# Two cross-partition maxima moved from TensorE and VectorE to GpSimd's partition reduce

## The chip, the cores and the metric

The kernel runs on one core of one Trainium2 chip. The metric is device microseconds (us) of one execution; the kernel before has a median of 211.69 us over 3 runs (211.41 to 211.85). PE is TensorE's matmul, PEld its weight load, DVE VectorE, ACT ScalarE, POOL GpSimd, SP SyncE. "L1290" is line 1290 of the kernel before.

## The reference

Input x has 2 x 512 tokens of 128 features. Four residual steps are added to it, each after a layernorm and scaled by a tanh gate: a differential cross-attention over 77 context tokens; a mixture of 8 experts of width 512; a cross-attention of 16 heads; and a gated feed-forward of width 352 with simulated 8-bit quantization. The change lies in the last:

```python
def _act_fake_quant(x, clip_factor):
    scale = jax.nn.sigmoid(clip_factor) * jnp.max(jnp.abs(x)) / QMAX
    return jnp.clip(_ste_round(x / scale), -QMAX - 1.0, QMAX) * scale
xq = _act_fake_quant(x, clip_x[0])
gate = jnp.einsum('bsh,ih->bsi', xq, _weight_fake_quant(w_gate))
up = jnp.einsum('bsh,ih->bsi', xq, _weight_fake_quant(w_up))
h = _act_fake_quant(jax.nn.silu(gate) * up, clip_down[0])
return jnp.einsum('bsi,hi->bsh', h, _weight_fake_quant(w_down))
```

Both calls need one number, the largest absolute value of a whole tensor. So nothing after either of them can start before the last element ahead of it is known.

## The kernel before

Tokens lie on the 128 partitions in 8 tiles of 128. Each engine has its own instruction list, written by hand in program order; semaphores order the lists against each other. `step` adds to an engine's own counter and `after(n)` waits for it. The expert phase, in the middle, keeps PE and DVE busy; the quantized feed-forward is the last stage and a chain of dependent steps.

The first maximum. DVE writes normalised tiles 2 to 7 to `xn` and reduces each partition's row to `xmx[:, 0:1]` (L1278). Later come tiles 0 and 1: POOL computes their `rstd` by a power (`inv_root(0, 10)`, L367), DVE normalises them (L1016) and reduces them to `xmx[:, 1:2]` (L1290). PE multiplies each column, broadcast over 128 columns, by the identity (`spread`), which puts all 128 partitions' values on every partition, in PSUM; the second product signals `xmxa_ready`. DVE reduces the 256 values of each partition (L1293), multiplies by `sig127` (L1294) and takes the reciprocal (L1295). DVE (L1298) and ACT (L661) then scale `xn`, PE transposes it (L688), DVE rounds it to `qT` (L1305, L1306), and PE multiplies by the gate and up weights, with Silu on ACT (L668).

The second maximum. DVE multiplies each of six parts of `hq` (L1322; half 0 and half 1 of the tokens, three tiles of the width) and reduces it (L1313), then reduces the six columns to `hmxr` (L1328). PE spreads it, DVE reduces 128 values (L1330), multiplies (L1331) and takes the reciprocal `shi` (L1332). Six parts are now scaled: part 0 by DVE (L1350), parts 1, 2, 3 and 5 by ACT (L677), part 4 (`HQ_POOL`) by POOL (L467). DVE rounds each part in order (L1356) and clips the one before it (L1344). PE's down product for half 0 waits for three clipped parts, for half 1 for all six. DVE scales (L1364) and adds (L1369) each half, and DMAs store it.

POOL's list around the change is: the power of L367 for n = 8, 9 and 10, then L467, and nothing after it.
Of the kernel before, what the change touches and what calls it, by code (L numbers as in the profile page):

```python
# [10 lines left out]
ALU = mybir.AluOpType  # L11
ACT = mybir.ActivationFunctionType
AX = mybir.AxisListType.X

P = 128
# [48 lines left out]
def build(nc, x, early, late, mask, l1w_in, ffnw_in, experts, out):  # L65
    st = ExitStack()
    with st:
        def sb(name, shape, dt=F32):
            return st.enter_context(nc.sbuf_tensor(name, shape, dt))

        def sem(name):
            return st.enter_context(nc.semaphore(name))

        ps = st.enter_context(nc.psum_tensor("ps", [P, 8, 512], F32))
# [3 lines left out]
        ident = sb("ident", [P, P])  # L78
# [15 lines left out]
        sig127 = sb("sig127", [P, 2])  # L94
# [9 lines left out]
        xn = sb("xn", [P, NTILE, D])  # L104
# [77 lines left out]
        sdg = sb("sdg", [P, D])  # L182
        sdgs = sb("sdgs", [P, D])
        xmx = sb("xmx", [P, 2])
        xmxa = sb("xmxa", [P, 1])
        sx = sb("sx", [P, 1])
        sxi = sb("sxi", [P, 1])
        qT = sb("qT", [P, T], BF16)
# [4 lines left out]
        hmxr = sb("hmxr", [P, 1])  # L193
        hmxa = sb("hmxa", [P, 1])
# [20 lines left out]
        s = {n: sem(n) for n in names}  # L215
# [34 lines left out]
        VOU = [(b, j0, nj) for b in range(B) for j0, nj in ((0, 4), (4, 4), (8, 2))]  # L250
        VOB = [0, 1]
        GUB = 2
        XMB, HMB = 6, 0
        HQ_DVE, HQ_POOL = 0, 4

# [97 lines left out]
        def _(eng):  # L354
# [8 lines left out]
            def inv_root(c, n):  # L363

                t0, nt = CH_T0[c], CH_NT[c]
                eng.wait_ge(s["ve_ready"], n)
                eng.tensor_tensor(rstd[:, t0:t0 + nt], ve[:, t0:t0 + nt], mhalf[:, t0:t0 + nt], ALU.pow).then_inc(  # L367
                    s["rstd_ready"], 1)
# [91 lines left out]
            inv_root(1, 8)  # L460
            inv_root(2, 9)
            inv_root(0, 10)

            eng.wait_ge(s["shi_ready"], 1)
            half, it = divmod(HQ_POOL, IT)
# [219 lines left out]
        def _(eng):  # L685
# [4 lines left out]
            def mm(dst, lhsT, rhs, start=True, stop=True):  # L690
                return eng.matmul(dst, lhsT, rhs, start=start, stop=stop)  # L691
# [254 lines left out]
                last.then_inc(s["pv1_ready"], 1)  # L946

            def spread(dst, col):

                return mm(dst, col.broadcast_to([P, P]), ident[:])

            eng.wait_ge(s["wgu_evac"], 1)
            eng.wait_ge(s["wq_evac"], 1)
            eng.wait_ge(s["sd_evac"], 1)
            eng.wait_ge(s["x3_ready"], B)

            eng.wait_ge(s["xmx_ready"], 1)
            spread(ps[:, XMB, 0:P], xmx[:, 0:1])
            eng.wait_ge(s["xmx_ready"], 2)  # L960
            spread(ps[:, XMB, P:2 * P], xmx[:, 1:2]).then_inc(s["xmxa_ready"], 1)
            for half in range(2):
                eng.wait_ge(s["qf_d" if half == 0 else "qf_a"], 1)
                for j in range(4):
# [2 lines left out]
            for u in range(2 * IT):  # L967
# [5 lines left out]
                for n in range(2):  # L973
                    last = mm(ps[0:rows, 2 * (u % 3) + GUB + n, :], wguT[:, n, it, 0:rows], qT[:, half * 512:(half + 1) * 512])
                last.then_inc(s["gu_ready"], 1)
            eng.wait_ge(s["hmx_ready"], 1)
            spread(ps[:, HMB, 0:P], hmxr[:]).then_inc(s["hmxa_ready"], 1)
            for half in range(2):
                eng.wait_ge(s["hqb_ready"], IT * (half + 1))
                for t in range(4 * half, 4 * half + 4):  # L980
# [8 lines left out]
        def _(eng):  # L989
            steps = [0]  # L990

            def step(ins):

                steps[0] += 1
                ins.then_inc(s["dve_step"], 1)
                return steps[0]

            def after(n):
                eng.wait_ge(s["dve_step"], n)
# [12 lines left out]
            def normalise(c, n):  # L1012

                eng.wait_ge(s["rstd_ready"], n)
                for j in range(CH_T0[c], CH_T0[c] + CH_NT[c]):
                    last = eng.tensor_scalar(xn[:, j, :], xs[:, j, :], mv[:, j, 0:1], rstd[:, j:j + 1],  # L1016
                                             ALU.subtract, ALU.mult)
                return last
# [252 lines left out]
            for c in (1, 2):  # L1271
# [3 lines left out]
            pt_copy_d(copy).then_inc(s["pt_evac_d"], 1)  # L1275
            normalise(1, 8)
            after(step(normalise(2, 9)))
            eng.tensor_reduce(xmx[:, 0:1], xn[:, 2:8, :], mybir.AxisListType.XY, ALU.max, apply_absolute_value=True).then_inc(  # L1278
                s["xmx_ready"], 1)
            after(x2b)  # L1280
            for b in range(B):
                eng.wait_ge(s["pv1_ready"], b + 1)
# [4 lines left out]
            after(step(normalise(0, 10)))  # L1287

            eng.tensor_reduce(xmx[:, 1:2], xn[:, 0:2, :], mybir.AxisListType.XY, ALU.max, apply_absolute_value=True).then_inc(  # L1290
                s["xmx_ready"], 1)
            eng.wait_ge(s["xmxa_ready"], 1)
            after(step(eng.tensor_reduce(xmxa[:], ps[:, XMB, 0:2 * P], AX, ALU.max)))  # L1293
            after(step(eng.tensor_tensor(sx[:], xmxa[:], sig127[:, 0:1], ALU.mult)))  # L1294
            eng.reciprocal(sxi[:], sx[:]).then_inc(s["sxi_ready"], 1)  # L1295
            eng.wait_ge(s["sxi_ready"], 1)

# [29 lines left out]
            after(n)  # L1327
            eng.tensor_reduce(hmxr[:], hmx[:], AX, ALU.max).then_inc(s["hmx_ready"], 1)  # L1328
            eng.wait_ge(s["hmxa_ready"], 1)
            after(step(eng.tensor_reduce(hmxa[:], ps[:, HMB, 0:P], AX, ALU.max)))  # L1330
            after(step(eng.tensor_tensor(sh[:], hmxa[:], sig127[:, 1:2], ALU.mult)))  # L1331
            eng.reciprocal(shi[:], sh[:]).then_inc(s["shi_ready"], 1)  # L1332
            eng.wait_ge(s["sd_evac"], 1)
# [87 lines left out]
```

## Time and profile before

| | us |
|---|---|
| median of the runs | 211.69 |
| the profiled execution, whole | 211.69 |
| its span, first to last record | 209.9 |
| busy PE, PEld | 164.4, 123.1 |
| busy DVE, ACT, POOL | 178.1, 98.1, 81.6 |

The span is the stretch that the records cover; 1.8 us of the execution lie around it. Busy time sums an engine's own instructions; in a stage that is one chain, it tells little, and the start and end of single instructions tell how long each link takes.

### The profile page before, as it was taken

To read this page: it belongs to the slowest core of one execution; us is meant where nothing else is said; L and a number is where in the kernel's file an instruction comes from. 1 tells how busy PE (TensorE), PEld (TensorE's weight loads), DVE (VectorE), ACT (ScalarE), POOL (GpSimd) and SP (SyncE) were. 2 spreads that over 40 slices of the span, in tenths; PEclk is the share of its full clock that TensorE was granted. 3 is DMA by queue.
4 is the path that set the end of the run, shared out by engine and by line. 5 is a ranking of instruction groups with operands and counts; after the bars stand their busy time and mean duration, and the time that the engine had idled before them with its cause. 6 is when DMAs were issued, how large, how long until landed. Compare 5 with 4: busy or idle time off the path is not lost.

```text
span 209.9 us, 2691 instructions
## 1 busy us (share of the span) xinstructions
PE 164.4 (78%) x759; PEld 123.1 (59%) x759; DVE 178.1 (85%) x355; ACT 98.1 (47%) x234; POOL 81.6 (39%) x81
## 2 busy tenths in 40 slices
PE   1789985799899979798998897989978859659132
PEld 1587863788676656565665575656655538532021
DVE  1957669668999999999999999999785999767895
ACT  2368426354372472454544634445227877036140
POOL 2600538322346274582463834826941054100010
PEclk9969975599999999999999999999999997976655
DMA  6990000500006050500502202011000000000003
GB/s 171 387 363 3 3 0 8 192 0 3 0 6 200 25 175 2 180 25 0 200 0 93 107 0 100 2 54 46 0 0 2 0 3 0 0 0 0 0 0 100
DMA packets 5354, 12.85 MB, mean 61 GB/s; under 512 B 600, under 2 KB 2776, under 8 KB 5088
## 3 DMA queue, kind: packets, MB, share of 16 engines
q1 hardware_dynamic: 4944, 12.53, 17.2%
q10 hardware_dynamic: 400, 0.20, 0.3%
q8 instruction: 4, 0.07, 0.1%
q14 instruction: 6, 0.05, 0.1%
HBM read 12.17 MB, written 0.56 MB: 61 GB/s over the span
## 4 chain that ended last, share of the span: by engine, by line
DVE 24%; issue 24%; PE 20%; POOL 19%; ACT 9%; DMA 2%; POOLq 0%; SPq 0%; DVEq 0%; ACTq 0%
PE ps L691 16%; POOL hlo L434 9%; DVE xn L1016 4%; POOL w1lo L387 4%; PE ps L688 4%; DVE hhi L1158 4%; POOL w2lo L392 3%; ACT PR L634 3%; POOL wqf L427 2%; DVE hmx L1313 2%; DVE l1w L1322 2%; ACT h L578 2%; DMA xs<-in_x 2%; DVE stats L1005 1%; DVE PR L1252 1%
## 5 line engine op out<-in xcount | busy, mean ns | idle before, releaser
L578 ACT ACTIVATE h<-ps,b1cur 128x512 f32<-128x512 f32 x64 | 42.9, 689 | 51.5 <-DVE b1cur L1145 18.9
L434 POOL TENSOR_TENSOR hlo<-h,hhi 128x512 fp32r<-128x512 f32 x24 | 32.7, 1362 | 57.6 <-DVE hhi L1158 57.6
L1161 DVE TENSOR_TENSOR hlo<-h,hhi 128x512 fp32r<-128x512 f32 x40 | 46.1, 1152 | 1.4
L1158 DVE CAST hhi<-h 128x512 fp32r<-128x512 f32 x64 | 33.1, 534 | 2.5 <-ACT h L578 2.4
L691 PE MATMUL ps<-hhi,w2hi 128*128 128x512 f32 x64 | 27.6, 431 | 8.6 <-POOL hlo L434 7.7
L691 PE MATMUL ps<-xhi,w1hi 128*128 128x512 f32 x64 | 26.3, 411 | 2.0 <-POOL w1lo L387 2.0
L691 PE MATMUL ps<-xlo,w1hi 128*128 128x512 f32 x64 | 25.4, 398 | 0.0
L691 PE MATMUL ps<-xhi,w1lo 128*128 128x512 f32 x64 | 25.4, 397 | 0.0
L691 PE MATMUL ps<-hhi,w2lo 128*128 128x512 f32 x64 | 25.3, 395 | 0.0
L691 PE MATMUL ps<-hlo,w2hi 128*128 128x512 f32 x64 | 25.2, 394 | 0.0
L691 PEld LDWEIGHTS ps<-hhi,w2hi 128*128 128x128 f32 x64 | 12.0, 187 | 19.7 <-POOL hlo L434 13.5
L691 PEld LDWEIGHTS ps<-xhi,w1hi 128*128 128x128 f32 x64 | 12.3, 192 | 6.8 <-issue 4.2
L367 POOL TENSOR_TENSOR rstd<-ve,mhalf 128x3 f32<-128x3 f32 (+1 forms) x10 | 8.1, 807 | 15.6 <-DVE ve L1010 15.6
L691 PEld LDWEIGHTS ps<-xhi,w1lo 128*128 128x128 f32 x64 | 12.2, 190 | 2.9
L691 PEld LDWEIGHTS ps<-hhi,w2lo 128*128 128x128 f32 x64 | 12.0, 188 | 2.9
L691 PEld LDWEIGHTS ps<-xlo,w1hi 128*128 128x128 f32 x64 | 12.2, 190 | 2.5
L691 PEld LDWEIGHTS ps<-hlo,w2hi 128*128 128x128 f32 x64 | 12.0, 188 | 1.8
L387 POOL TENSOR_TENSOR w1lo<-raw,w1hi 128x512 fp32r<-128x512 f32 x8 | 12.5, 1568 | 0.0
L1016 DVE TENSOR_SCALAR xn<-xs,mv,rstd 128x128 f32<-128x128 f32 x26 | 11.8, 516 | 0.8 <-POOL rstd L367 0.8
L1201 DVE TENSOR_TENSOR acc<-acc,ytmp 128x512 f32<-128x512 f32 x12 | 11.4, 952 | 0.4
L691 PE MATMUL ps<-kv1T,l1w 64*128 64x154 f32 x64 | 11.5, 333 | 0.3 <-ACT kv1T L524 0.3
L688 PE MATMUL ps<-ident,xn 128*128 128x128 f32 x26 | 6.1, 365 | 7.0 <-DVE xn L1016 5.6
(176 smaller groups left out, 290.8 us busy)
## 6 DMA issues: line engine op xcount, KB each, us to landing
raw<-in_experts SPq DMA_DIRECT2D x8, 512.0 KB, 4.8
G<-gates_dram SPq DMA_DIRECT2D x8, 512.0 KB, 3.8
l1w<-in_l1w SPq DMA_DIRECT2D x2, 1024.0 KB, 7.8
wf_raw<-in_ffnw SPq DMA_DIRECT2D x1, 560.0 KB, 10.3
xs<-in_x SPq DMA_DIRECT2D x2, 192.0 KB, 3.5
early_sb<-in_early SPq DMA_DIRECT2D x1, 333.0 KB, 3.3
out<-xs SPq DMA_DIRECT2D x2, 128.0 KB, 1.8
late_sb<-in_late SPq DMA_DIRECT2D x1, 223.0 KB, 4.0
```

The lines of the kernel that those rows point to most:

```text
L367: eng.tensor_tensor(rstd[:, t0:t0 + nt], ve[:, t0:t0 + nt], mhalf[:, t0:t0 + nt], ALU.pow).then_inc(s["rstd_ready"], 1)
L387: eng.tensor_tensor(w1lo[:, slot, :], raw[:, slot, 0:F], w1hi[:, slot, :].bitcast(F32), ALU.subtract).then_inc(s["w1_split"], 1)
L392: eng.tensor_tensor(w2lo[:, slot, :], raw[:, slot, F:], w2hi[:, slot, :].bitcast(F32), ALU.subtract).then_inc(s["w2_split"], 1)
L434: eng.tensor_tensor(hlo[:, hs, :], h32[:, hs, :], hhi[:, hs, :].bitcast(F32), ALU.subtract).then_inc(s["lo_pool"], 1)
L578: eng.activation(h32[:, hs, :], ps[:, hs, :], ACT.Relu, bias=b1cur[:, slot, ft:ft + 1]).then_inc(s["h32_ready"], 1)
L634: last = eng.activation(PR[:, 0, h * S:(h + 1) * S], SC[:, 0, h, :], ACT.Exp, bias=nmx1[:, 0, h:h + 1], accum_out=se1[:, 0, h:h + 1])
L688: return eng.transpose(dst, src, ident[0:n, 0:n])
L691: return eng.matmul(dst, lhsT, rhs, start=start, stop=stop)
L1016: last = eng.tensor_scalar(xn[:, j, :], xs[:, j, :], mv[:, j, 0:1], rstd[:, j:j + 1], ALU.subtract, ALU.mult)
L1158: eng.tensor_copy(hhi[:, hs, :], h32[:, hs, :]).then_inc(s["hi_ready"], 1)
L1161: eng.tensor_tensor(hlo[:, hs, :], h32[:, hs, :], hhi[:, hs, :].bitcast(F32), ALU.subtract).then_inc(s["lo_dve"], 1)
L1201: eng.tensor_tensor(acc[:, t], acc[:, t], ytmp[:, ci, :], ALU.add).then_inc(s["y_done"], 1)
```

## The change

The two PE products and the DVE reductions of PSUM behind them go. POOL gets two `partition_all_reduce` instructions with the largest absolute value as operation, between the power for n = 10 and L467: one over the two columns of `xmx` and one over `hmxr`. Each writes the result to all 128 partitions in SBUF. The greater of the two columns is taken in the multiplication that makes `sx`. The reduction of tiles 2 to 7 no longer signals `xmx_ready`, since POOL's instruction takes both columns at once; DVE waits for it by its own counter.

```diff
-        xmxa = sb("xmxa", [P, 1])
+        xmxa = sb("xmxa", [P, 2])
...
             inv_root(0, 10)
+
+            RMAX = bass.bass_isa.ReduceOp.absmax
+            eng.wait_ge(s["xmx_ready"], 1)
+            eng.partition_all_reduce(xmxa[:], xmx[:], P, RMAX).then_inc(s["xmxa_ready"], 1)
+            eng.wait_ge(s["hmx_ready"], 1)
+            eng.partition_all_reduce(hmxa[:], hmxr[:], P, RMAX).then_inc(s["hmxa_ready"], 1)
 
             eng.wait_ge(s["shi_ready"], 1)
...
-            eng.wait_ge(s["xmx_ready"], 1)
-            spread(ps[:, XMB, 0:P], xmx[:, 0:1])
-            eng.wait_ge(s["xmx_ready"], 2)
-            spread(ps[:, XMB, P:2 * P], xmx[:, 1:2]).then_inc(s["xmxa_ready"], 1)
...
-            eng.wait_ge(s["hmx_ready"], 1)
-            spread(ps[:, HMB, 0:P], hmxr[:]).then_inc(s["hmxa_ready"], 1)
...
-            eng.tensor_reduce(xmx[:, 0:1], xn[:, 2:8, :], mybir.AxisListType.XY, ALU.max, apply_absolute_value=True).then_inc(
-                s["xmx_ready"], 1)
+            n_xmx = step(eng.tensor_reduce(xmx[:, 0:1], xn[:, 2:8, :], mybir.AxisListType.XY, ALU.max,
+                                           apply_absolute_value=True))
...
+            after(n_xmx)
             eng.tensor_reduce(xmx[:, 1:2], xn[:, 0:2, :], mybir.AxisListType.XY, ALU.max, apply_absolute_value=True).then_inc(
                 s["xmx_ready"], 1)
             eng.wait_ge(s["xmxa_ready"], 1)
-            after(step(eng.tensor_reduce(xmxa[:], ps[:, XMB, 0:2 * P], AX, ALU.max)))
-            after(step(eng.tensor_tensor(sx[:], xmxa[:], sig127[:, 0:1], ALU.mult)))
+            after(step(eng.scalar_tensor_tensor(sx[:], xmxa[:, 0:1], xmxa[:, 1:2], sig127[:, 0:1], ALU.max, ALU.mult)))
...
-            after(step(eng.tensor_reduce(hmxa[:], ps[:, HMB, 0:P], AX, ALU.max)))
```

## Rows read from the trace of the kernel before

**Rows 1.** The page, chain that ended last: its shares by engine.

```profile
DVE 24%; issue 24%; PE 20%; POOL 19%; ACT 9%; DMA 2%; POOLq 0%; SPq 0%; DVEq 0%; ACTq 0%
```

**Rows 2.** The chain in order of time, last stage: start us, us, what.

```profile
184.58 0.50 PE ps L691 x2
...
198.56 0.81 PE ps L691 x2
```

**Rows 3.** Waits from 170 us: engine line <- releaser: us, times, longest.

```profile
POOL l1w L467 <- DVE shi L1332: 16.7, 1, 16.7
```

**Rows 4.** Timeline, first maximum: start us, us, engine line op [idle before <-releaser].

```profile
182.74 0.69 POOL L367 TENSOR_TENSOR rstd<-ve,mhalf 128x2 f32<-128x2 f32 x1 [4.16 <-DVE ve L1010]
183.47 0.60 DVE L1016 TENSOR_SCALAR xn<-xs,mv,rstd 128x128 f32<-128x128 f32 x2 [0.81 <-POOL rstd L367]
184.11 0.42 DVE L1290 TENSOR_REDUCE xmx<-xn 128x1 f32<-128x256 f32 x1
...
185.11 0.42 DVE L1293 TENSOR_REDUCE xmxa<-ps 128x1 f32<-128x256 f32 x1 [0.58 <-PE ps L691]
185.56 0.16 DVE L1294 TENSOR_TENSOR sx<-xmxa,sig 128x1 f32<-128x1 f32 x1
```

**Rows 5.** Timeline, second maximum.

```profile
198.35 0.16 DVE L1328 TENSOR_REDUCE hmxr<-hmx 128x1 f32<-128x6 f32 x1
...
199.39 0.29 DVE L1330 TENSOR_REDUCE hmxa<-ps 128x1 f32<-128x128 f32 x1 [0.89 <-PE ps L691]
199.72 0.16 DVE L1331 TENSOR_TENSOR sh<-hmxa,sig 128x1 f32<-128x1 f32 x1
199.91 0.16 DVE L1332 RECIPROCAL shi<-sh 128x1 f32<-128x1 f32 x1
...
200.18 0.96 POOL L467 TENSOR_SCALAR l1w<-l1w,shi 128x512 f32<-128x512 f32 x1 [16.74 <-DVE shi L1332]
```

**Rows 6.** Timeline, rounding of the six parts and the end.

```profile
202.94 0.41 DVE L1356 TENSOR_SCALAR kv1T<-l1w 128x512 bf16<-128x512 f32 x1
203.07 2.48 PEld L691 LDWEIGHTS ps<-wdT,kv1T 128*128 128x128 bf16 x24 [4.00 <-DVE kv1T L1344]
203.07 2.74 PE L691 MATMUL ps<-wdT,kv1T 128*128 128x128 bf16 x24 [3.71 <-DVE kv1T L1344]
...
203.81 0.48 DVE L1344 TENSOR_SCALAR kv1T<-kv1T 128x512 bf16<-128x512 bf16 x2
204.64 0.69 DVE L1364 TENSOR_TENSOR xT<-ps,sdgs 128x512 f32<-128x512 f32 x1 [0.35 <-PE ps L691]
...
205.97 0.69 DVE L1364 TENSOR_TENSOR xT<-ps,sdgs 128x512 f32<-128x512 f32 x1
```

**Rows 7.** Timeline, start of the kernel.

```profile
0.40 0.10 POOL L1411 MEMSET const-uint8-127<- 128x1 uint8 x1
...
0.96 0.20 POOL L371 MEMSET ident<- 128x128 f32 x1
1.40 0.29 POOL L372 TENSOR_SCALAR_AFFINE_SELECT ident<-ident 128x128 f32<-128x128 f32 x1 [0.24 <-POOL ident L371]
...
7.38 2.09 DVE L1016 TENSOR_SCALAR xn<-xs,mv,rstd 128x128 f32<-128x128 f32 x5
```

**Rows 8.** The page, DMA queues: packets, MB, share of 16 engines' span.

```profile
q14 instruction: 6, 0.05, 0.1%
```

**Rows 9.** DMA issues: tiles, KB each, median us to landing.

```profile
wf_raw<-in_ffnw SPq DMA_DIRECT2D x1, 560.0 KB, 10.3
...
xs<-in_x SPq DMA_DIRECT2D x1, 128.0 KB, 2.2
```

**Rows 10.** Timeline, other rows of ACT and POOL.

```profile
186.70 1.28 ACT L668 ACT_TABLE_LOAD   x1
```

**Rows 11.** Timeline of POOL alone: its longest instruction after 130 us.

```profile
132.56 1.74 POOL L387 TENSOR_TENSOR w1lo<-raw,w1hi 128x512 fp32r<-128x512 f32 x1
```

**Rows 12.** Windows: us, PE, PEld, DVE, ACT, POOL busy, PEclk.

```profile
186.00:188.00 2.00, 1.50 (x7) 1.50 (x8) 0.94 (x4) 1.96 (x2) 0.00 (x0) 0.50 0.00 0
...
202.00:204.00 2.00, 0.93 (x9) 0.93 (x10) 2.00 (x8) 0.67 (x2) 0.00 (x0) 0.50 0.00 0
```

More of the change, by code:

```diff
@@ L252, in build @@
         GUB = 2
-        XMB, HMB = 6, 0
         HQ_DVE, HQ_POOL = 0, 4
@@ L946, in _ @@
                 last.then_inc(s["pv1_ready"], 1)
-            def spread(dst, col):
-                return mm(dst, col.broadcast_to([P, P]), ident[:])
             eng.wait_ge(s["wgu_evac"], 1)
```

## The prediction, written before the changed kernel ran

> **What bounds the kernel now.** I read the page's chain of waits first. It changes engine all the time, and no engine has more than 24% of it [rows 1]; the last stage is a chain of dependent steps. The same chain in order of time shows both PE products of the change as links: 0.50 us for the first maximum, 0.81 us for the second [rows 2]. So what is removed lies on the path, and what takes its place does too. The waits then tell of POOL: it has nothing to do for 16.7 us ahead of L467 [rows 3]. It has room, but its list is in order, and it has an instruction on both sides of the new ones: the power at 182.74, which DVE waits for, and L467 at 200.18, whose result DVE needs at 202.94 [rows 4 to 6].
>
> **What each maximum costs now.** First: `xmx` is complete at 184.11 + 0.42 = 184.53, and `sx` starts at 185.56 [rows 4]. That is 1.03 us, made of PE's product with its handovers (0.58 of idle DVE) and the 0.42 us reduction. Second: `hmxr` is complete at 198.51 and `sh` starts at 199.72, so 1.21 us [rows 5]. Removing both is worth at most 2.24 us.
>
> **What is added.** Call A the time of one reduction on POOL and L the time to exchange POOL's resident routines. The trace shows neither.
>
> A: below, the shortest POOL row, 0.10 us for one element per partition [rows 7]; above, the longest of my rows, 1.74 us for 512 elements from two inputs [rows 11]. The new instructions have two and one elements. The nearest is the power over two elements, 0.69 us [rows 4], also more than a plain pass; I take A = 0.7 for both.
>
> L: below, the 0.24 us of idle ahead of L372, where the compiler's one selecting instruction of the kernel before stands [rows 7]. That one selects the set that the kernel uses throughout, so I take it as a case in which nothing had to be fetched. Above, the longest landing, 10.3 us [rows 9]. Between them I build it from the nearest rows. Moving code: an instruction queue needed 0.1% of 16 engines' 209.9 us, 3.4 us, for 0.05 MB [rows 8]. Getting a fetch under way and landed: 2.2 us for the quickest load of x [rows 9]. Putting the new set in place: 1.28 us, ACT's own exchange of tables [rows 10]. The sum is L = 6.9 us. It is nearer to the upper end, because code has to come over a queue and can't be a free choice of a pointer.
>
> **First maximum.** The selecting instruction stands behind the power, without a wait, so the exchange starts when the power ends: 182.74 + 0.69 = 183.43 [rows 4]. While it runs, DVE normalises and reduces until 184.53, which covers 1.1 us of it. The reduction starts at 183.43 + L, and `sx` at 183.43 + L + A + 0.04, the 0.04 being the handover from POOL to DVE after the power (183.43 to 183.47). Against 185.56 this is L + A - 2.09 = 5.51 us later. Behind the waiting DVE instruction stands everything that DVE has left; ACT waits for `sxi`, PE for the scaled `xn`: nobody has other work. The multiplication with a maximum in it replaces one of equal size (0.16 us); the wait for DVE's own counter is for a reduction done some 4 us before; both cost nothing. PE's product of the first column, made while DVE still normalised, lay beside other work and gives nothing back.
>
> **Second maximum.** `hmxr` ends at 198.51; with 0.05 us of handover, A and 0.04 us back, `sh` starts at 198.60 + A instead of 199.72: A - 1.12 = -0.42 us. This is the part that gains.
>
> **Behind the second maximum.** The exchange back starts as the reduction ends. `sh` starts 0.04 us after that end, and DVE needs part 4 at 202.94, which is 3.22 us after `sh` [rows 5, 6]; so there are 3.26 us of cover, filled by the reciprocal and the parts 0 to 3. L467 begins L after the reduction, takes 0.96 us [rows 5] and 0.04 us to be seen. DVE stalls for L + 1.00 - 3.26 = L - 2.26 us in front of part 4, with part 3's clip, part 5 and both halves' output behind it. PE does the first half's down product inside the stall, since it needs only parts 0 to 2. So DVE's idle 0.35 us for it goes, but the second half's 12 products now come next: half of 2.74 us, 1.37, after the last clip at 204.29, with 0.21 us of handovers and dispatch, gives 205.87 where 205.97 is shown [rows 6]. That gives back 0.10 us. Term: L - 2.36 = 4.54 us.
>
> **The clock of PE** costs nothing new: it is granted 0.50, the lower level (1.2 GHz), already when the transposes behind the first maximum run and when the down products run, PE having been mostly idle before both [rows 12]. A longer idle can't make these slower.
>
> **Sum.** 5.51 - 0.42 + 4.54 = 9.63 us, in letters 2L + 2A - 5.57. The profiled execution took 211.69 us, which is the median of the runs too, so the forecast is 221.3 us.
>
> A rule that speaks against the change is in the Trainium skill, GPSIMD Engine Reference, section 2.1, Instruction dispatch: POOL's routines are loadable, and the first call of a freshly loaded one pays for loading it, about 6 us (5.95 measured). No row here shows such a load; my estimate from rows is 6.9. By the page's figure the sum would be 2 x 5.95 + 1.4 - 5.57 = 7.7, so 219.4 us by that estimate.
>
> **Rivals.**
>
> 1. No exchange costs anything: the routines are at hand, as ahead of L372 with its 0.24 us [rows 7]. Then the first reduction starts at 184.57, `sx` moves by A - 0.95, `sh` by A - 1.12, and L467 starts with `shi` as before: 2A - 2.07 = -0.67 us, 211.0 us. This is the rival on the other side. It decides below the L at which both exchanges hide under the covers named, about 1.1 and 2.3 us, and with A under 1.04 us. For it: the idle ahead of L372. Against it: that row selects a set that is in use anyway.
>
> 2. Only one exchange is paid, because the set with the reduction would stay and serve L467, or the second load finds its code near: L + 2A - 3.21 = 5.1 us, 216.8 us. For it: nothing in the trace; the compiler's tables speak against it.
>
 It starts when the memset ends, at 1.16, ends at 8.06; then come L372 (0.29) and the power of the first tiles (0.7), and DVE, which began to normalise at 7.38, begins near 9.1 [rows 7]: 1.7 us more on a chain that feeds everything after it, 223.0 us. For it: the selecting instruction is there. Against it: the kernel ends with the first set resident.
>
> 4. Reduction or exchange is far dearer than the rows that I used: with L at the upper bound of 10.3 and A at 1.74 the sum is 18.5 us, 230.2 us.
>
> **Chances.** Forecast (two exchanges, L from 5 to 9 us, giving 5.8 to 13.8 us, so 217.5 to 225.5) 0.62. Rival 1 0.07, rival 2 0.09, rival 3 0.12, rival 4 0.10. The predicted time is the forecast's, 221.3. The range is 216.5 to 227: it takes in rivals 2 and 3 and the lower part of 4, and leaves out rival 1 and the dearest part of 4. A measurement of this kernel tells 0.2%, 0.4 us, from no change. Faster by more than that comes from rival 1 with a short reduction, 0.05; within it, rival 1 with A near 1, 0.02; slower 0.93.
>
> **What would show it.** In the trace of the changed kernel: a gap of 6 to 8 us on POOL between the power's end and the first reduction, with DVE's `sx` waiting for POOL and the whole later part moved by about 5.5 us; the second reduction right behind `hmxr`, and `sh` 0.7 to 0.8 us after it; then a second gap of the same length ahead of L467, with DVE idle some 4.6 us before its rounding of part 4, while PE has finished the first half's down product. Start of the kernel and expert phase unchanged; a later L372 would show rival 3. If POOL goes from the power to the reduction without such a gap, the forecast is wrong and the time lies within 1 us of before. If the gaps are there but of another length, L is mis-sized and each 1 us of it is worth 2 us.

## Result: 219.6 us, 3.7% slower, and the profile after

The changed kernel takes 219.6 us (median of 4 runs, 219.57 to 219.62; two further executions took 219.2 and 220.7) where the kernel before took 211.77 beside it; the ratio is 1.037 with a 95% interval of 1.033 to 1.041. Here and below the medians are over all timed runs, and the ratios leave out executions that were disturbed, as one of 223.9 us here was, so a ratio says more than two medians. A few profiled executions have another time than the median, since the loads at the start landed up to 1 us later; I therefore compare stretches of the last stage, each from its own first instruction.

Line numbers differ from kernel to kernel. In the changed kernel the power is L366, the two reductions on POOL are L465 and L467, and POOL's part 4 is L472. Its timeline around the first maximum (start us, us, engine, line, operation, idle before and what ended it), against [rows 4]:

```profile
183.18 0.70 POOL L366 TENSOR_TENSOR rstd<-ve,mhalf 128x2 f32<-128x2 f32 x1 [4.18 <-DVE ve L1004]
183.91 0.60 DVE L1010 TENSOR_SCALAR xn<-xs,mv,rstd 128x128 f32<-128x128 f32 x2 [0.81 <-POOL rstd L366]
184.55 0.42 DVE L1285 TENSOR_REDUCE xmx<-xn 128x1 f32<-128x256 f32 x1
190.02 0.37 POOL L465 PARTITION_ALL_REDUCE xmxa<-xmx  x1 [6.14 <-issue]
190.42 0.22 DVE L1288 SCALAR_TENSOR_TENSOR sx<-xmxa,sig 128x1 f32<-128x1 f32 x1 [5.45 <-POOL xmxa L465]
...
203.33 0.16 DVE L1322 TENSOR_REDUCE hmxr<-hmx 128x1 f32<-128x6 f32 x1
203.59 0.40 POOL L467 PARTITION_ALL_REDUCE hmxa<-hmxr  x1 [13.20 <-DVE hmxr L1322]
204.02 0.16 DVE L1324 TENSOR_TENSOR sh<-hmxa,sig 128x1 f32<-128x1 f32 x1 [0.54 <-POOL hmxa L467]
...
207.09 1.46 PE L696 MATMUL ps<-wdT,kv1T 128*128 128x128 bf16 x12 [7.98 <-DVE kv1T L1337]
210.87 0.68 POOL L472 TENSOR_SCALAR l1w<-l1w,shi 128x512 f32<-128x512 f32 x1 [6.88 <-issue]
211.58 0.43 DVE L1349 TENSOR_SCALAR kv1T<-l1w 128x512 bf16<-128x512 f32 x1 [4.55 <-POOL l1w L472]
...
214.50 0.69 DVE L1357 TENSOR_TENSOR xT<-ps,sdgs 128x512 f32<-128x512 f32 x1 [0.23 <-PE ps L696]
```

Two rows of POOL carry "<-issue": idle in which it waited for no event that the profile shows. The first is 6.14 us, from the end of the power (183.88) to the reduction, although the data had been ready since 184.97. The second is 6.88 us, ahead of L472. The reductions themselves take 0.37 and 0.40 us. The second one has no such gap: 13.20 us of idle, ended by DVE's `hmxr`. The selecting instructions, two for each change, are in the trace too (operation, count, ns each, first and last start). They stand where the gaps begin, right behind the power and right behind the second reduction, and take next to nothing:

```profile
L465 POOLq MODIFY_POOL_CONFIG  x2: 11/11/11, 183.8 to 183.9; - x2
L472 POOLq MODIFY_POOL_CONFIG  x2: 85/85/85, 203.9 to 204.0; - x2
```

What fills the gaps has no row of its own, and no DMA packet is recorded in either of them (183.88 to 190.02 and 203.99 to 210.87 us). So these gaps are the price of a change, but the trace doesn't show what it consists of.

What each stretch was and became:

| stretch | before | after | difference |
|---|---|---|---|
| `xmx` complete to `sx` | 184.53 to 185.56, 1.03 | 184.97 to 190.42, 5.45 | +4.42 |
| `sx` to `hmxr` | 185.56 to 198.35, 12.79 | 190.42 to 203.33, 12.91 | +0.12 |
| `hmxr` complete to `sh` | 198.51 to 199.72, 1.21 | 203.49 to 204.02, 0.53 | -0.68 |
| `sh` to the last scaling on DVE | 199.72 to 205.97, 6.25 | 204.02 to 214.50, 10.48 | +4.23 |

They make 8.09 us. The rest of the difference between the spans (218.5 to 209.9, 8.6) lies ahead: everything from 183 on is 0.44 us late, from the later pieces of x landing 0.49 us later at the start, which the timed runs don't show on the whole (7.8 us between the medians).

The waits of the changed kernel from 170 us (engine, line, releaser: us in total, times, longest), against [rows 3]:

```profile
POOL l1w L472 <- issue: 6.9, 1, 6.9
POOL xmxa L465 <- issue: 6.1, 1, 6.1
DVE sx L1288 <- POOL xmxa L465: 5.5, 1, 5.5
DVE kv1T L1349 <- POOL l1w L472: 4.6, 1, 4.6
```

Each gap of POOL has its wait of DVE: 6.1 becomes 5.5, since DVE had work for a while, and 6.9 becomes 4.6, since parts 0 to 3 came first.

### The profile page after: what moved, and what is told of

Its sections match the earlier page's. It is cut to its first block, busy times and chain, and to the rows that moved or that the text cites. A ratio compares the mean times of both kernels' runs of the same rounds, so it can differ in the third digit from the quotient of the medians.

```text
span 218.5 us, 2683 instructions
## 1 busy us (share of the span) xinstructions
PE 162.1 (74%) x752; PEld 122.0 (56%) x753; DVE 177.2 (81%) x353; ACT 97.9 (45%) x234; POOL 82.2 (38%) x83
## 4 chain that ended last, share of the span: by engine, by line
issue 26%; DVE 21%; POOL 19%; PE 18%; ACT 9%; POOLq 4%; DMA 2%; SPq 0%; DVEq 0%; ACTq 0%
PE ps L696 15%; POOL hlo L433 8%; DVE xn L1010 4%; POOL w1lo L386 4%; PE ps L693 4%; DVE hhi L1152 3%; POOL w2lo L391 3%; POOLq L67 3%; ACT PR L639 3%; POOL wqf L426 2%; DMA xs<-in_x 2%; DVE hmx L1307 2%; DVE l1w L1316 2%; ACT h L583 2%; DVE stats L999 1%
## 5 line engine op out<-in xcount | busy, mean ns | idle before, releaser
L366 POOL TENSOR_TENSOR rstd<-ve,mhalf 128x3 f32<-128x3 f32 (+1 forms) x10 | 8.1, 810 | 15.8 <-DVE ve L1004 15.8
L693 PEld LDWEIGHTS ps<-ident,xn 128*128 128x128 f32 x26 | 3.9, 185 | 17.0 <-issue 11.2
L696 PE MATMUL ps<-wdT,kv1T 128*128 128x128 bf16 (+1 forms) x24 | 2.9, 312 | 12.4 <-DVE kv1T L1337 12.4
```

The lines of the kernel that those rows point to most:

```text
L693: return eng.transpose(dst, src, ident[0:n, 0:n])
```

## The experiments

The theory: POOL pays 6 to 7 us for each change of its set of routines, beginning when its list reaches the change, and only what nothing covers counts. Its rival: the cost falls on the first call of a routine after a change, at the time when the call is due.

**One maximum at a time.** `first_only` has the second spread and reduction back on PE and DVE:

```diff
+            eng.wait_ge(s["hmx_ready"], 1)
+            mm(ps[:, 0, 0:P], hmxr[:].broadcast_to([P, P]), ident[:]).then_inc(s["hmxa_ready"], 1)
...
+            after(step(eng.tensor_reduce(hmxa[:], ps[:, 0, 0:P], AX, ALU.max)))
...
-            eng.wait_ge(s["hmx_ready"], 1)
-            eng.partition_all_reduce(hmxa[:], hmxr[:], P, RMAX).then_inc(s["hmxa_ready"], 1)
```

> Only the first maximum goes by POOL; the second stays on PE and DVE. Theory 1 (POOL pays 6 to 7 us for each change of its set, from the moment its queue reaches the change, and only the uncovered part counts): the first gap stays, +4.4 us as in the changed kernel; the change back starts near 190.4 and ends near 197.3, long before L467 needs it, so nothing behind the second maximum moves: 216.1 to 216.3 us. Theory 2 (the cost falls on the first call of a routine after a change, when the call itself is due, so that idle time can't cover it): L467 would again come 6 to 7 us after shi, and the time would be near 220.3 us. L467 itself should again take about 0.96 us as in the kernel before, since DVE works beside it, and not the 0.68 us of the changed kernel.

Measured: 217.0 us in the median, 216.1 in the profiled execution, the shortest of the four; ratio 1.025 (1.022 to 1.028). The ratio is 5.3 us, against some 4.5 expected; in its trace `xmx` to `sx` takes 4.95 us, 3.92 more than before, and the stretches behind it 0.1 us more. What the other executions lost beyond that isn't shown. Its timeline:

```profile
183.11 0.70 POOL L366 TENSOR_TENSOR rstd<-ve,mhalf 128x2 f32<-128x2 f32 x1 [4.72 <-DVE ve L1004]
...
189.44 0.37 POOL L465 PARTITION_ALL_REDUCE xmxa<-xmx  x1 [5.63 <-issue]
...
204.60 0.94 POOL L470 TENSOR_SCALAR l1w<-l1w,shi 128x512 f32<-128x512 f32 x1 [14.79 <-DVE shi L1326]
```

The first gap is there, 5.63 us. L470 waited for `shi` alone: the change back had passed unseen in 14.79 us of idle. L470 takes 0.94 us again, beside DVE, and not the 0.68 us that it took while DVE stood still.

`second_only` is the counterpart: the kernel before, with the second maximum alone on POOL.

```diff
+            eng.wait_ge(s["hmx_ready"], 1)
+            eng.partition_all_reduce(hmxa[:], hmxr[:], P, RMAX).then_inc(s["hmxa_ready"], 1)
...
-            spread(ps[:, HMB, 0:P], hmxr[:]).then_inc(s["hmxa_ready"], 1)
...
-            after(step(eng.tensor_reduce(hmxa[:], ps[:, HMB, 0:P], AX, ALU.max)))
```

> Only the second maximum goes by POOL; the first stays on PE and DVE. Theory 1: the change of set starts at 183.4 and is over near 189.6, 9 us before the reduction is due, so the reduction starts right after hmxr and gains 0.7 us; the change back ahead of L467 is uncovered, +4.2 us: 215.3 us, with DVE idle some 4.5 us before part 4. Theory 2 (the cost is paid when the first call is due): the reduction starts 6 us after hmxr, another +6 us: near 221 us.

Measured: 215.3 us, ratio 1.018 (1.014 to 1.023). Its timeline:

```profile
198.34 0.16 DVE L1330 TENSOR_REDUCE hmxr<-hmx 128x1 f32<-128x6 f32 x1
198.64 0.41 POOL L466 PARTITION_ALL_REDUCE hmxa<-hmxr  x1 [15.00 <-DVE hmxr L1330]
...
206.11 0.68 POOL L471 TENSOR_SCALAR l1w<-l1w,shi 128x512 f32<-128x512 f32 x1 [7.06 <-issue]
206.82 0.43 DVE L1357 TENSOR_SCALAR kv1T<-l1w 128x512 bf16<-128x512 f32 x1 [4.73 <-POOL l1w L471]
```

The selecting instructions stand 15 us ahead of the reduction, behind the power, which ends at 183.64:

```profile
L466 POOLq MODIFY_POOL_CONFIG  x2: 11/11/11, 183.6 to 183.6; - x2
```

The first call of the reduction comes 0.14 us after its data, after 15 us of idle. So the cost isn't tied to the call, and the rival falls. The way back, which nothing covers, costs 7.06 us on POOL and 4.73 us on DVE.

**A change and a change back more.** `both_between` is the changed kernel with one idle instruction of the first set between the reductions:

```diff
             eng.partition_all_reduce(xmxa[:], xmx[:], P, RMAX).then_inc(s["xmxa_ready"], 1)
+            eng.tensor_scalar(spare[:], mhalf[:, 0:1], 1.0, None, ALU.mult)
             eng.wait_ge(s["hmx_ready"], 1)
```

> The changed kernel with one more POOL instruction, a scaling of one element per partition into an unused tile, between the two reductions: it forces a change back and another one there in POOL's 13 us of idle. Theory 1: POOL is busy from 190.4 with 6.9 + 0.2 + 6.1 us of changes and ends near 203.6, just when the second reduction is due: 219.6 to 220.2 us, two more gaps of 6 to 7 us on POOL that DVE hardly sees. Rival (only the first fetch of each set is dear, later ones find their code near): both added gaps are short, under 1 us, and the one ahead of L467 too, which would give 215 to 216 us.

Measured: 220.1 us, ratio 1.038 (1.034 to 1.041), against 1.037 for the changed kernel. POOL's waits from 180 us:

```profile
POOL spare L467 <- issue: 7.4, 1, 7.4
POOL l1w L474 <- issue: 7.0, 1, 7.0
POOL hmxa L469 <- DVE hmxr L1324: 5.8, 1, 5.8
POOL xmxa L466 <- issue: 5.6, 1, 5.6
```

Four changes in one execution, each at the full price: going back to a set that was there 8 us ago is no cheaper. The third is put down to DVE, but the reduction began 0.37 us after `hmxr` instead of 0.10, so it was the change, of 5.77 us, that came last by a little. 13 us of added work on POOL cost DVE 0.28 us (its wait for the reduction is 0.82 us and not 0.54).

**Nothing of the first set behind the reductions.** `both_act4` is the changed kernel with part 4 of `hq` scaled by ACT:

```diff
-        HQ_DVE, HQ_POOL = 0, 4
+        HQ_DVE, HQ_POOL = 0, None
...
-            eng.tensor_scalar(hq[:, it, t], hq[:, it, t], shi[:], MAGIC, ALU.mult, ALU.add).then_inc(s["hqf_ready_p"], 1)
```

> The changed kernel, and part 4 of hq is scaled by ACT between its parts 3 and 5 instead of by POOL, so nothing of the first set follows the second reduction in POOL's list. Theory 1: the stall behind the second maximum goes, the gap ahead of the first reduction stays: +4.4 - 0.7 + 0 to 0.2 us for ACT's fifth part, 215.4 to 215.7 us; DVE idle before part 4 under 0.2 us. Rival: the stall was not the change of set but work on POOL after a reduction, or a reset at the program's end that still has to be waited for: then the time stays above 218 us.

Measured: 219.4 us, ratio 1.035 (1.032 to 1.038). My expectation missed by 4 us, though what it said of the last stage holds: from `sh` to the last scaling on DVE it is 5.98 us:

```profile
208.60 0.16 DVE L1319 TENSOR_TENSOR sh<-hmxa,sig 128x1 f32<-128x1 f32 x1 [0.54 <-POOL hmxa L467]
...
214.58 0.69 DVE L1352 TENSOR_TENSOR xT<-ps,sdgs 128x512 f32<-128x512 f32 x1
```

The time was lost elsewhere. The timeline of its first microseconds, against [rows 7]:

```profile
0.96 0.20 POOL L370 MEMSET ident<- 128x128 f32 x1
...
9.81 0.28 POOL L371 TENSOR_SCALAR_AFFINE_SELECT ident<-ident 128x128 f32<-128x128 f32 x1 [8.65 <-issue]
10.09 2.39 POOL L366 TENSOR_TENSOR rstd<-ve,mhalf 128x2 f32<-128x2 f32 x3
10.85 0.60 DVE L1005 TENSOR_SCALAR xn<-xs,mv,rstd 128x128 f32<-128x128 f32 x2 [2.91 <-POOL rstd L366]
```

This looks like my rival 3, in a kernel that calls it up: it leaves POOL with the reduction's set, and ahead of the first instruction that needs the elementwise set there are 8.65 us of idle, where the kernel before has 0.24 and the changed kernel 0.49. That an execution finds what the last one left is so far only an explanation; `second_back` and `both_back` below test it.

`second_act4` has the second maximum alone on POOL and part 4 on ACT.

> Second maximum by POOL, first by PE and DVE as before, part 4 scaled by ACT. The change of set is covered by POOL's idle, and none has to be made back before the output. Theory 1: only the gain of the reduction is left, -0.7 us: 211.0 us (ratio 0.997). Rival: a reset of the set at the program's end counts, or the cover fails: 212 to 217 us.

Measured: 214.7 us, ratio 1.012 (1.010 to 1.015), 3.7 us above what I expected and in the same way:

```profile
9.14 0.28 POOL L372 TENSOR_SCALAR_AFFINE_SELECT ident<-ident 128x128 f32<-128x128 f32 x1 [7.98 <-issue]
```

`before_act4` is the control, the kernel before with the same edit of part 4.

> Control: the kernel before with part 4 scaled by ACT instead of POOL. ACT's five parts take 0.63 us each from 200.11, so part 4 is ready at about 202.65 and part 5 at 203.3, ahead of DVE's need at 202.94 and 203.47: 211.7 us, unchanged within 0.1. If DVE waits for ACT, up to 0.3 us more; if POOL beside DVE had slowed DVE down, up to 0.3 us less.

Measured: 211.8 us, ratio 0.999 (0.997 to 1.001): no difference that can be told. The 0.27 us by which `both_act4` is shorter behind `sh` (5.98 us, against 6.25 in the kernel before) would be 0.1%. The other kernels with part 4 on ACT have 5.98 or 5.99 us there too, so this gain is part 4's and not the reductions'.

`second_six_act4` is `second_act4` with six columns reduced on POOL; DVE takes the largest of the six behind it and no longer ahead of it (the lines for that are left out here):

```diff
-            eng.partition_all_reduce(hmxa[:], hmxr[:], P, RMAX).then_inc(s["hmxa_ready"], 1)
+            eng.partition_all_reduce(hmxa[:], hmx[:], P, RMAX).then_inc(s["hmxa_ready"], 1)
```

> As second maximum by POOL with part 4 on ACT, but POOL reduces all six columns of hmx and DVE takes the largest of the six afterwards instead of before. The result is the same. It measures how a reduction on POOL grows with its columns. If its time is fixed (0.37 us for two columns, 0.40 for one in the changed kernel), it stays at 0.4 and the time equals that with one column, 211.0 us. If it grows by 0.12 us for each column, it takes 1.0 us and the time is 0.6 us more.

Measured: 214.7 us, ratio 1.013 (1.010 to 1.017), the same as with one column (and, like it, with the change at the start, so 3.7 us above what I expected). Its timeline:

```profile
202.16 0.41 POOL L466 PARTITION_ALL_REDUCE hmxa<-hmx  x1 [15.13 <-DVE hmx L1325]
```

0.41 us for six columns as for one: from one to six columns the time doesn't grow.

**Going back inside the kernel.** If the start was slow because of the set left behind, an idle instruction of the first set at the end of POOL's list must mend it, since the change back can run while DVE and the stores finish. `second_back` and `both_back` add it to `second_act4` and `both_act4`:

```diff
             eng.partition_all_reduce(hmxa[:], hmxr[:], P, RMAX).then_inc(s["hmxa_ready"], 1)
+            eng.tensor_scalar(spare[:], mhalf[:, 0:1], 1.0, None, ALU.mult)
```

> The kernel with only the second maximum on POOL and part 4 on ACT, with one more POOL instruction at the end of POOL's list, a scaling of one element per partition into an unused tile. It makes POOL go back to the first set inside the kernel's tail (from about 199.0 to 206, while the output needs until 209.9), so that the next execution finds that set. Theory (the set that an execution leaves is the one that the next one finds; what was lost at the start was a full change there): L372 is back near 1.6 us instead of 9.1, and the time is 211.0 us, 0.7 less than before. Rival (the start is slow for another reason, or the change in the tail holds up the end of the program): 213 us or more.

Measured: 211.2 us, ratio 0.995 (0.991 to 0.998). Its timeline, at the start and the end:

```profile
1.66 0.29 POOL L373 TENSOR_SCALAR_AFFINE_SELECT ident<-ident 128x128 f32<-128x128 f32 x1 [0.49 <-POOL ident L372]
...
206.84 0.26 POOL L468 TENSOR_SCALAR spare<-mhalf 128x1 f32<-128x1 f32 x1 [7.65 <-issue]
```

> Both maxima on POOL, part 4 on ACT, and the same idle instruction at the end of POOL's list. Theory: the gap ahead of the first reduction (+4.4 us) is all that is left, less 0.7 us at the second: 215.5 us. The change back starts at about 204 and ends near 211, before the output is stored at 214. Rival as for the kernel beside it: 218 us or more.

Measured: 215.7 us, ratio 1.014 (1.009 to 1.020). In both the start is as before and the loss of 3 us and more is gone: the medians are 3.5 and 3.7 us below those of `second_act4` and `both_act4`. One instruction at the end of the list moved the start of the next execution, so the set is inherited. What is left in `both_back` is the first gap alone:

```profile
190.25 0.37 POOL L466 PARTITION_ALL_REDUCE xmxa<-xmx  x1 [5.63 <-issue]
```

**Room for the first change too.** The change can't start before the power for the last two tiles, which is of the first set. `both_early` adds to `both_back`:

```diff
-            inv_root(0, 10)
...
+            eng.wait_ge(s["ve_ready"], 10)
+            eng.activation(rstd[:, 0:2], ve[:, 0:2], ACT.Sqrt).then_inc(s["rstd_ready"], 1)
...
+            eng.wait_ge(s["rstd_ready"], 10)
+            after(step(eng.reciprocal(rstd[:, 0:2], rstd[:, 0:2])))
```

> The same, and the power for the last two tiles, which stands between POOL's earlier work and the first reduction, is replaced by a square root on ACT and a reciprocal on DVE. So the change of set starts when the power for n = 9 ends, at 178.6, and is over at 184.7 to 185.2. Theory: both changes are nearly covered. The root path takes about 0.2 + 0.2 us and two handovers where POOL took 0.81 us, so xmx is complete near 184.2; the first reduction runs from 184.7 and sx starts at 185.1 to 185.6 (before: 185.56), the second gains 0.7 us: 210.6 to 211.1 us. If the change started only when the reduction is due, 215 us.

Measured: 210.4 us, ratio 0.990 (0.984 to 0.995); I had expected 210.6 to 211.1. Its timeline:

```profile
178.74 0.85 POOL L367 TENSOR_TENSOR rstd<-ve,mhalf 128x3 f32<-128x3 f32 x1 [0.26 <-DVE ve L1002]
...
183.72 0.20 ACT L662 ACTIVATE rstd<-ve 128x2 f32<-128x2 f32 x1 [2.95 <-DVE ve L1002]
183.95 0.17 DVE L1280 RECIPROCAL rstd<-rstd 128x2 f32<-128x2 f32 x1 [0.27 <-ACT rstd L662]
...
184.79 0.42 DVE L1285 TENSOR_REDUCE xmx<-xn 128x1 f32<-128x256 f32 x1
185.38 0.37 POOL L465 PARTITION_ALL_REDUCE xmxa<-xmx  x1 [5.79 <-DVE xmx L1285]
185.78 0.22 DVE L1288 SCALAR_TENSOR_TENSOR sx<-xmxa,sig 128x1 f32<-128x1 f32 x1 [0.57 <-POOL xmxa L465]
```

The change fits into 5.79 us of idle, and the reduction starts 0.17 us after its data. The shortest change out in these kernels takes 5.63 us, so this one began within 0.2 us of the end of the power at 179.59. `xmx` complete to `sx` is now 0.57 us, where before it was 1.03. With both changes covered, both maxima are faster on POOL than on PE, by 0.46 us here and by 0.68 us from `hmxr` to `sh` (198.45 to 198.98).

Not all that this trace gains is theirs. 0.27 us are part 4's, as above, and another 0.3 us come from `sx` to `hmxr`, 12.51 us where the kernel before has 12.79: PE's clock fell later, so DVE waits 0.74 us for the first transposes and not 1.06. From 186 to 188 us it was granted 0.82 of full speed, where [rows 12] have 0.50 (us, busy PE, PEld, DVE, ACT and POOL, PEclk):

```profile
186.00:188.00 2.00, 1.13 (x8) 1.17 (x8) 1.20 (x5) 1.75 (x2) 0.00 (x0) 0.82 0.00 0
```

Whether the edits or only this execution made it fall later isn't shown.

`before_root` is the control: the kernel before with only that root.

> Control: the kernel before with only that square root on ACT and reciprocal on DVE in place of POOL's power for the last two tiles. ACT is idle there for 7 us, and its two further table loads of 1.3 us lie in that idle. Between 0.2 and 0.4 us faster: 211.3 to 211.5 us. If it alone is faster than the kernel with both maxima on POOL, the reductions on POOL bring nothing.

Measured: 211.8 us, ratio 0.997 (0.994 to 1.001). The power's place cost DVE 0.81 us of idle [rows 4], root and reciprocal cost it 0.44 (0.27 of idle and 0.17 of work), so it may give 0.4 us, but the measurement can't tell that from nothing. The estimate for `both_early`, 0.990, lies outside the intervals of both controls, but its own interval and that of `before_root` overlap by 0.001; and no kernel has the root and part 4 on ACT together without the reductions. So that the reductions bring something beyond these two edits rests on the trace's 0.46 and 0.68 us rather than on the times.

## Why the prediction was right, and where its terms were off

**Two changes of set, one on each side of the reductions.** Right in place and number: there are two gaps where I had two, of 6.14 and 6.88 us where I had 6.9 for each. The estimate for L, put together from a transfer of code, a landing and ACT's exchange of tables, came out 0.76 us too high for the way out and right for the way back. That it came so near is luck in good part. No row shows a change made of these three parts: the page of the changed kernel has the same 6 packets and 0.05 MB on the instruction queue as [rows 8] though it makes two changes more, and no packet falls into either gap. The first part, 3.4 us, was a share of 0.1% as the page rounds it, and a time summed over 16 engines. That the two differ I hadn't thought of: over all the kernels out is 5.6 to 6.1 us, back 6.9 to 7.7; what sets these spreads, and why back is dearer, isn't shown. The Trainium skill, GPSIMD Engine Reference, section 2.1, Instruction dispatch, has approximately 6 us for loading a freshly loaded routine, with no visible instruction for it in the profile. The rows agree on the way out (5.6 to 6.1 us) and on the loading having no row ("issue"); the way back is dearer. That section puts the cost on the first call. `second_only` differs: its first call starts 0.14 us after its data, with the selecting instructions 15 us ahead of it, so here the change went ahead of the call. The sum by the page's figure, 219.4 us, lies nearer to 219.6 than my 221.3, but partly by luck: it has the same A, too long by 0.3 us twice, against a way back of 6.88 us.

**The reduction itself.** The other mis-sized term: I took A = 0.7 from the power's row, and it is 0.37 and 0.40. The two together are 0.63 us of my surplus. The power, 0.69 us for two elements, was too dear a neighbour.

**First maximum.** 5.51 us forecast, 4.42 measured: 0.76 from L and 0.33 from A. The reduction that DVE's own counter waits for was done 3.4 us before, not some 4; it costs nothing all the same.

**Second maximum.** -0.42 forecast, -0.68 measured. Here A gives 0.30 back, and the handover from DVE to POOL took 0.10 us instead of 0.05.

**Behind it.** 4.54 forecast, 4.23 measured. L was right; the step that I left out is that L467 would run alone. It took 0.68 us, not the 0.96 of [rows 5], with DVE idle. The 0.28 us between them are the difference. That PE would do the first half's product inside the stall is shown by the row at 207.09, nearly 4 us ahead of L472.

**The clock.** As forecast it plays no part in this change; `sx` to `hmxr` grew by 0.12 us only, and 0.06 of it is the multiplication with the maximum in it, which takes 0.22 us where I had put it equal to the 0.16 of the old one.

**The rivals.** Rival 1, no cost, is excluded by two "issue" rows. Rival 2, one exchange, by the second of them. Rival 3 didn't happen here (L371 starts at 1.65), for the reason that I gave against it, that the kernel ends with the first set; `both_act4` and `both_back` together show that the reason is the true one. The price of it was more than my 1.7 us: in `both_act4` the power n = 10 stands at 187.96 instead of 183.18, and the median is 3.7 us above `both_back`'s. I had counted only the delay of the first normalisation with a change of 6.9 us; beside the loads of the start it takes 8.0 to 8.7. Rival 4 is excluded by gaps of 6.14 and 6.88 us against its 10.3, and reductions of 0.37 and 0.40 us against its 1.74.

The sum of 9.63 us against 8.09 in the stretches: 0.78 too much for L, 0.63 for A and 0.28 for L467 make 1.69; 0.12 us between the maxima and 0.05 of handover were too little.

## What to carry to other kernels

An operation's own duration is not its price: on POOL ask which set of routines it needs, what stands before it and after it in POOL's list, and what set the kernel leaves behind. In these kernels a change out takes 5.6 to 6.1 us and back 6.9 to 7.7, but it starts as soon as the list reaches it, so idle time covers it; to use that, clear the list of other work ahead of it rather than making the operation faster. When a stage far from an edit moves, look at the first microseconds: an execution can inherit a state from the one before.

## What the runs showed that I had not expected

- POOL and DVE lose time beside each other. POOL's scaling of 128x512 takes 0.94 to 0.96 us beside DVE and 0.68 us alone, and DVE's two roundings beside it take 1.05 us, against 0.76 us when ACT does part 4. The lines are from the kernel before and from `both_act4`:

```profile
200.69 1.05 DVE L1356 TENSOR_SCALAR kv1T<-l1w 128x512 bf16<-128x512 f32 x2
...
209.57 0.76 DVE L1344 TENSOR_SCALAR kv1T<-l1w 128x512 bf16<-128x512 f32 x2
```

  DVE's loss is POOL's doing, since ACT scales parts beside DVE in both kernels. For POOL's own loss the rows can't tell DVE from ACT, which works beside it in the one case and in the other doesn't. The Trainium skill, Advanced Engine Details and Errata, section GPSIMD Details, says that POOL shares a read and a write interface with DVE, and that this conflicts with DVE instructions in a 2-port mode or with two inputs from SBUF. The trace agrees that both lose, 0.28 and 0.29 us; in which mode DVE's instructions ran no row shows. So part 4 on POOL took no load off the chain: without it the tail is 0.27 us shorter.
- A change of set is dearer while the loads of the start run: 8.65 us in `both_act4`, against 6.9 to 7.7 for the same set later. That the loads are the cause is only argued from their being there.
- A reduction over all 128 partitions takes 0.37 to 0.41 us on POOL, for one, two and six columns.
